# Adjacency, weights and pools of the last two stages of a four-stage graph network loaded earlier, x through two queues

### What is the reference?

```python
x = _layernorm(x + _L0_gnn_ref(x, L0_gnn_H, adj, ...))            # hypergraph attention
x = _layernorm(x + _L1_gnn_ref(x, adj, L1_gnn_Wh, ...))           # 8-head graph attention
x = _layernorm(x + _L2_gnn_ref(x, adj, L2_gnn_intervention_value, L2_gnn_W1, ...))
x = _layernorm(x + _L3_gnn_ref(x, L3_gnn_node_embeddings, adj, L3_gnn_weights_pool, ...))

def _L2_gnn_ref(causal_vars, adj_matrix, intervention_value, W1, b1, W2, b2, intervention_idx):
    v = causal_vars.at[:, intervention_idx].set(intervention_value)
    for _ in range(3):
        effects = jnp.einsum('nm,bmd->bnd', adj_matrix, v)
        h = jnp.concatenate([v, effects], axis=-1)
        h = jax.nn.relu(jnp.einsum('bnk,dk->bnd', h, W1) + b1)
        v = jnp.einsum('bnk,dk->bnd', h, W2) + b2
    return v

def _L3_gnn_ref(x, node_embeddings, lap, weights_pool, bias_pool):
    apt = jax.nn.softmax(jax.nn.relu(node_embeddings @ node_embeddings.T), axis=1)
    # supports: I, lap, 2 lap^2 - I, apt
    weights = jnp.einsum('nd,dkio->nkio', node_embeddings, weights_pool)
    bias = node_embeddings @ bias_pool
    x_g = jnp.einsum('knm,bmc->bknc', supports, x)
    return jnp.einsum('bnki,nkio->bno', jnp.transpose(x_g, (0, 2, 1, 3)), weights) + bias
```

### What was edited?

The transposed adjacency gets one buffer (`matrix`), used by both last stages and laid over `graph`. The attention stage loads it, with the causal weights laid over `fence`, after its last mask. The causal stage loads the Chebyshev embeddings and pools. In both last stages half of the tiles of x are issued by ScalarE. `relu` and `probs` of the Chebyshev stage lie in the scratch buffer too.

```diff
-def multi_head_gat(nc, bank, io, weighted, x_in, x_out):
+def causal_weights(scratch):
+
+    return (scratch[0:C, 0:3 * P].rearrange("c (i n) -> c i n", n=P), scratch[:, 3 * P:3 * P + 1], scratch[:, 3 * P + 1:3 * P + 2],
+            scratch[:, 4 * P:5 * P])
+
+
+def multi_head_gat(nc, bank, io, adjT_dram, weighted, graph, matrix, scratch, x_in, x_out):
...
-        graph = sb("g_graph", [P, NT, N])
-        fence = sb("g_fence", [P, NT, N], BF16)
+        fence = scratch[:, :].bitcast(BF16).rearrange("p (t n) -> p t n", n=N)
...
+                sp.wait_ge(e["g_masked"], NT * index(LAST + 1))
+                w_stage, b1, b2, b2_row = causal_weights(scratch)
+                for k in range(2):
+                    half = slice(k * C, (k + 1) * C)
+                    for i, src in enumerate((io["L2_gnn_W1"][:, 0:C], io["L2_gnn_W1"][:, C:2 * C], io["L2_gnn_W2"])):
+                        sp.dma_start(w_stage[:, i, half], src).then_inc(e["g_next_loaded"], 16)
+                    sp.dma_start(b1[half, :], io["L2_gnn_b1"].rearrange("(c o) -> c o", o=1)).then_inc(e["g_next_loaded"], 16)
+                    sp.dma_start(b2[half, :], io["L2_gnn_b2"].rearrange("(c o) -> c o", o=1)).then_inc(e["g_next_loaded"], 16)
+                    sp.dma_start(b2_row[:, half], io["L2_gnn_b2"].partition_broadcast(P)).then_inc(e["g_next_loaded"], 16)
+                sp.dma_start(matrix[:, :, :].bitcast(F32), adjT_dram.rearrange("(t p) n -> p t n", p=P)).then_inc(e["g_next_loaded"], 16)
                 sp.wait_ge(e["g_norm"], 7 * BATCH)
                 for f in range(2):
                     sp.dma_start(x_out[BATCH - 1].rearrange("(f j p) c -> f p j c", f=2, p=P)[f], y[:, :, f, :]).then_inc(e["g_stored"], 16)
                 sp.wait_ge(e["g_stored"], 32 * BATCH)
+                sp.wait_ge(e["g_next_loaded"], 16 * 13)
...
-def causal_steps(nc, bank, io, adjT_dram, weighted, x_in, x_out):
+def causal_steps(nc, bank, io, weighted, matrix, scratch, chebyshev, x_in, x_out):
...
-        adjT_short = sb("c_adjT", [P, NT, N], F32R)
+        adjT_short = matrix
         adjT = adjT_short[:, :, :].bitcast(F32)
         ident = sb("c_ident", [P, P])
-        w_stage = sb("c_w_stage", [C, 3, P])
+        w_stage, b1, b2, b2_row = causal_weights(scratch)
+        embed2, pool_w, pool_b = chebyshev
...
-                for t in range(NT):
+                for t in range(0, NT, 2):
                     sp.dma_start(x_rows[:, t, :, :], xr[:, t, :, :]).then_inc(e["c_x_loaded"], 16)
-                for k in range(2):
-                    half = slice(k * C, (k + 1) * C)
-                    for i, src in enumerate((io["L2_gnn_W1"][:, 0:C], io["L2_gnn_W1"][:, C:2 * C], io["L2_gnn_W2"])):
-                        sp.dma_start(w_stage[:, i, half], src).then_inc(e["c_w_loaded"], 16)
-                    sp.dma_start(b1[half, :], io["L2_gnn_b1"].rearrange("(c o) -> c o", o=1)).then_inc(e["c_w_loaded"], 16)
-                    sp.dma_start(b2[half, :], io["L2_gnn_b2"].rearrange("(c o) -> c o", o=1)).then_inc(e["c_w_loaded"], 16)
-                    sp.dma_start(b2_row[:, half], io["L2_gnn_b2"].partition_broadcast(P)).then_inc(e["c_w_loaded"], 16)
                 sp.wait_ge(e["c_w_zeroed"], 2)
                 for k in range(2):
                     half = slice(k * C, (k + 1) * C)
                     sp.dma_start(w2_rows[half, half], io["L2_gnn_W2"]).then_inc(e["c_w_loaded"], 16)
                 sp.wait_ge(e["c_v0_loaded"], 16)
                 sp.dma_start(v_first[0:1, :, :], io["L2_gnn_intervention_value"].unsqueeze(1).broadcast_to([1, BATCH, C])).then_inc(e["c_intervened"], 16)
-                sp.dma_start(adjT, adjT_dram.rearrange("(t p) n -> p t n", p=P)).then_inc(e["c_adj_loaded"], 16)
+                sp.wait_ge(e["c_next_zeroed"], 1)
+                D = io["L3_gnn_node_embeddings"].shape[1]
+                for m in range(2):
+                    sp.dma_start(embed2[:, :, m * QUAD:m * QUAD + D], io["L3_gnn_node_embeddings"].rearrange("(t p) d -> p t d", p=P)).then_inc(e["c_next_loaded"], 16)
+                sp.dma_start(pool_b[:, :], io["L3_gnn_bias_pool"]).then_inc(e["c_next_loaded"], 16)
+                for k in range(4):
+                    sp.dma_start(pool_w[(k % 2) * C:(k % 2 + 1) * C, k // 2, :, :],
+                                 io["L3_gnn_weights_pool"][:, k, :, :].rearrange("d i o -> i d o")).then_inc(e["c_next_loaded"], 16)
                 out_rows = x_out.rearrange("b (t p) c -> b p t c", p=P)
                 for p in range(PAIRS):
...
                 sp.wait_ge(e["c_stored"], 32 * PAIRS)
+                sp.wait_ge(e["c_next_loaded"], 16 * 7)
...
-                pe.wait_ge(e["c_w_loaded"], 16 * 14)
...
+                pe.wait_ge(e["c_w_loaded"], 16 * 2)
...
-                pe.wait_ge(e["c_adj_loaded"], 16)
...
+                xr = x_in.rearrange("b (t p) c -> p t b c", p=P)
+                for t in range(1, NT, 2):
+                    nc.scalar.dma_start(x_rows[:, t, :, :], xr[:, t, :, :]).then_inc(e["c_x_loaded"], 16)
...
+                nc.gpsimd.memset(embed2[:, :, :], 0.0).then_inc(e["c_next_zeroed"], 1)
...
-def adaptive_chebyshev(nc, bank, io, adjT_dram, weighted, x_in, x_out):
+def adaptive_chebyshev(nc, bank, io, weighted, matrix, scratch, loaded, x_in, x_out):
...
-        relu = sb("k_relu", [P, N])
-        probs = [sb(f"k_probs{k}", [P, N]) for k in range(2)]
+        relu = scratch[:, 0:N]
+        probs = [scratch[:, (k + 1) * N:(k + 2) * N] for k in range(2)]
...
-                sp.wait_ge(e["k_e_zeroed"], 1)
-                for m in range(2):
-                    sp.dma_start(embed2[:, :, m * QUAD:m * QUAD + D], io["L3_gnn_node_embeddings"].rearrange("(t p) d -> p t d", p=P)).then_inc(e["k_e_loaded"], 16)
-                sp.dma_start(pool_b[:, :], io["L3_gnn_bias_pool"]).then_inc(e["k_b_loaded"], 16)
-                for t in range(NT):
+                for t in range(0, NT, 2):
                     sp.dma_start(g01[:, t, :, 0, :], x_in.rearrange("b (t p) c -> p t b c", p=P)[:, t, :, :]).then_inc(e["k_x_loaded"], 16)
-                sp.dma_start(adjT, adjT_dram.rearrange("(t p) n -> p t n", p=P)).then_inc(e["k_adj_loaded"], 16)
-                for k in range(4):
-                    sp.dma_start(pool_w[(k % 2) * C:(k % 2 + 1) * C, k // 2, :, :],
-                                 io["L3_gnn_weights_pool"][:, k, :, :].rearrange("d i o -> i d o")).then_inc(e["k_w_loaded"], 16)
...
-                pe.wait_ge(e["k_e_loaded"], 32)
...
-                pe.wait_ge(e["k_b_loaded"], 16)
...
-                            pe.wait_ge(e["k_adj_loaded"], 16)
...
-                pe.wait_ge(e["k_w_loaded"], 16 * 4)
...
+                for t in range(1, NT, 2):
+                    nc.scalar.dma_start(g01[:, t, :, 0, :], x_in.rearrange("b (t p) c -> p t b c", p=P)[:, t, :, :]).then_inc(e["k_x_loaded"], 16)
...
-        multi_head_gat(nc, bank, io, weighted, x1, x2)
-        causal_steps(nc, bank, io, adjT, weighted, x2, x3)
-        adaptive_chebyshev(nc, bank, io, adjT, weighted, x3, out)
+        with nc.sbuf_tensor("graph", [P, NT, N], F32) as graph:
+            pass
+        matrix = ctx.enter_context(nc.sbuf_tensor("matrix", [P, NT, N], F32R))
+        scratch = ctx.enter_context(nc.sbuf_tensor("scratch", [P, NT * HN], F32))
+        multi_head_gat(nc, bank, io, adjT, weighted, graph, matrix, scratch, x1, x2)
+        D = io["L3_gnn_node_embeddings"].shape[1]
+        embed2 = ctx.enter_context(nc.sbuf_tensor("embed2", [P, NT, QUAD + D], F32))
+        pool_w = ctx.enter_context(nc.sbuf_tensor("pool_w", [P, 2, D, C], F32))
+        pool_b = ctx.enter_context(nc.sbuf_tensor("pool_b", [D, C], F32))
+        causal_steps(nc, bank, io, weighted, matrix, scratch, (embed2, pool_w, pool_b), x2, x3)
+        adaptive_chebyshev(nc, bank, io, weighted, matrix, scratch, (embed2, pool_w, pool_b), x3, out)
```

More of the change, by code:

```diff
@@ L1091, in multi_head_gat @@
                          "g_part_copied g_hidden g_hT_ready g_hT_copied g_h_stored g_h_loaded g_o_ready g_o_copied "
-                         "g_o_leaky g_norm g_reduced g_stored g_graphed")
+                         "g_o_leaky g_norm g_reduced g_stored g_graphed g_next_loaded")
         X_LOADS, V_LOADS = 32, 64
@@ L1603, in causal_steps @@
         w_two = sb("c_w_two", [P, 2, P])
-        b1 = sb("c_b1", [P, 1])
-        b2 = sb("c_b2", [P, 1])
         b1_two = sb("c_b1_two", [P, 1])
-        b2_row = sb("c_b2_row", [P, P])
         row_bias = sb("c_row_bias", [P, 2, P])
@@ L1629, in columns @@
             return v[:, :, 2 * p:2 * p + 2, :].rearrange("p t b c -> p t (b c)")
-        e = events(bank, "c_w_loaded c_adj_loaded c_v0_loaded c_x_loaded c_zeroed c_ident_ready c_w_zeroed c_half_ready c_bias_zeroed "
+        e = events(bank, "c_w_loaded c_next_zeroed c_next_loaded c_v0_loaded c_x_loaded c_zeroed c_ident_ready c_w_zeroed c_half_ready c_bias_zeroed "
```

(9 more changed lines are left out.)

### What does the profiler show before the change?

The page is one execution under the profiler, slowest core; times in us unless marked ns, Lnnn a source line. Parts: engine busy times, 40 slices in busy tenths (PEclk is TensorE's granted clock), DMA queues, the critical chain, the costliest instruction groups (busy, mean ns, idle before and its releaser), DMA issues. The chain is left out here.

```text
span 3096.2 us, 66367 instructions
## 1 busy us (share of the span) xinstructions
PE 2672.9 (86%) x27587; PEld 1201.2 (39%) x27587; DVE 2413.5 (78%) x2730; ACT 2002.8 (65%) x2747; POOL 2011.7 (65%) x1476
## 2 busy tenths in 40 slices
PE   5878878878659999999999999999999759599997
PEld 3212222211124444444444444444444347374443
DVE  5798988989749898999889998999989411331998
ACT  3788887878637887888878878788888411220110
POOL 0688888888737778878778787887878523300000
PEclk7989999999879999999999999999999879699999
DMA  4000000000040020020200202002010130400000
GB/s 133 8 1 8 1 11 4 8 8 8 14 106 2 2 30 8 2 40 2 39 2 2 39 2 39 2 2 39 2 22 2 22 92 1 117 8 1 4 11 14
DMA packets 178949, 66.35 MB, mean 21 GB/s; under 512 B 165074, under 2 KB 174546, under 8 KB 178642
## 3 DMA queue, kind: packets, MB, share of 16 engines
q1 hardware_dynamic: 177058, 61.83, 9.9%
q10 hardware_dynamic: 1584, 0.20, 0.0%
HBM read 47.33 MB, written 14.68 MB: 20 GB/s over the span
## 5 line engine op out<-in xcount | busy, mean ns | idle before, releaser
L1528 DVE CUSTOM_DVE_ANT_0 g_tile<-g_ps_s,g_fence 128x1024 f32<-128x1024 f32 x576 | 705.3, 1225 | 164.1 <-PE g_ps_s L1162 95.4
L1540 DVE STREAM_TRANSPOSE g_turned<-g_tile 128x1024 f32<-128x1024 f32 x576 | 714.4, 1240 | 2.0 <-POOL g_tile L1465 1.5
L1319 ACT ACTIVATE g_tile<-g_tile,g_least 128x1024 f32<-128x1024 f32 x576 | 658.8, 1145 | 74.1 <-DVE g_least L1528 74.1
L1465 POOL TENSOR_TENSOR g_tile<-g_tile,g_row_inv 128x1024 f32<-128x1024 f32 x360 | 682.9, 1897 | 28.2
L333 POOL TENSOR_TENSOR h_weighted<-h_elu,h_coef 128x1024 f32<-128x1024 f32 x256 | 605.8, 2373 | 114.5 <-DVE h_elu L942 102.9
L1162 PE MATMUL g_ps_s<-g_x_fold,g_query 64*128 64x512 f32 x2048 | 567.7, 639 | 11.3 <-DVE g_least L1528 10.2
L1194 PE MATMUL g_ps_m<-g_turned,g_x_value 32*64 32x256 f32 x16384 | 525.1, 383 | 22.0 <-issue 18.1
L1459 POOL TENSOR_TENSOR g_row_inv<-g_row_sum,g_minus_one 128x1 f32<-128x1 f32 x576 | 322.1, 560 | 285.7 <-ACT g_tile L1319 284.0
L1194 PEld LDWEIGHTS g_ps_m<-g_turned,g_x_value 32*64 32x64 f32 x16384 | 343.5, 131 | 305.9 <-issue 264.0
L546 PE MATMUL h_ps_c<-h_hT,h_pick 64*64 64x512 f32 x2048 | 290.3, 638 | 148.7 <-DVE h_shifted L917 148.4
L917 DVE SCALAR_TENSOR_TENSOR h_shifted<-h_ps_c,h_agg,h_beta 128x1024 f32<-128x1024 f32 x256 | 327.4, 1279 | 53.6 <-PE h_ps_c L546 45.5
(11 more groups left out here) (343 smaller groups left out, 3118.7 us busy)
## 6 DMA issues: line engine op xcount, KB each, us to landing
g_x_value<-x SPq DMA_DIRECT2D x32, 256.0 KB, 6.2
g_h_value<-g_hidden SPq DMA_DIRECT2D x32, 256.0 KB, 5.8
h_weighted<-in_adj SPq DMA_DIRECT2D x8, 512.0 KB, 10.2
adjT<-h_adjT SPq DMA_DIRECT2D x8, 512.0 KB, 5.8
g_graph<-in_adj SPq DMA_DIRECT2D x8, 512.0 KB, 7.7
c_adjT<-adjT SPq DMA_DIRECT2D x1, 4096.0 KB, 14.0
k_adjT<-adjT SPq DMA_DIRECT2D x1, 4096.0 KB, 16.2
h_x_rows<-in_x SPq DMA_DIRECT2D x10, 256.0 KB, 3.8
```

The lines of the kernel that those rows point to most:

```text
L1319: nc.scalar.activation(tile[k][:, :], tile[k][:, :], ACT.Exp, bias=least[k][:, :], scale=-1.0, accum_out=row_sum[k][:, :]).then_inc(e["g_p ...
L1465: nc.gpsimd.tensor_tensor(tile[k][:, :], tile[k][:, :], row_inv[k][:, :].broadcast_to([P, N]), ALU.mult).then_inc(e["g_scaled_pool"], 1)
L1528: nc.vector.tensor_tensor_reduce(out=tile[k][:, :], in0=ps_s[n % 2][:, :], in1=fence[:, i, :], scale=1.0, scalar=-LOWEST, op0=ALU.add, op1 ...
L1540: nc.vector.transpose(turned[index(u) % 2][:, :, i, :], tile[n % SLOTS][:, :].rearrange("p (m n) -> p m n", n=ROWS)).then_inc(e["g_turned" ...
```

### How fast was the old version?

| | us |
|---|---|
| three runs | 3100.36, 3097.07, 3097.53 (median 3097.53) |
| the profiled execution, its time and its span | 3097.98, 3096.2 |

### What was predicted before the run?

The prediction took TensorE's idle waits for loads in two gaps as what the change acts on, with DMA engines limiting x in the Chebyshev stage. It summed 8.5 - 2 + 3 = 9.5 us, giving 3088 us, range 3083 to 3093.

### What happened to the run time?

| | median us | lowest to highest | runs |
|---|---|---|---|
| before | 3105.21 | 3097.07 to 3108.82 | 20 |
| after | 3097.51 | 3089.63 to 3103.89 | 20 |

The account below looks back on a forecast made before the run.

Parts of the forecast that it names:

- the same sum: Whole kernel: 8.5 us at the causal stage, less 2 at attention's end, plus 3 in the Chebyshev stage: 9.5 us gained.
- That wait will end about 8.5 us sooner.: Ahead of the causal stage: TensorE's wait ends near 2501 instead of 2508.7, three transposes (0.55 us) go; gain about 8.5 us.
- a way to no gain: 4 MB hold attention up 4 to 5 us, intervention row lands only near 2504; total near 3095; no separate chance given.
- The adjacency was no late wait there, so its removal adds nothing.: Causal stage: the adjacency load was no late wait, so taking it out of the stage adds nothing.
- 4 MB ahead of the last stores of y cost about 2 us.: Attention stage's end: last stores queue behind the 4 MB, landing near 2489, so the block ends about 2 us later.
- The Chebyshev stage gains about 3 us.: Chebyshev stage's start: x lands 3 to 4 us sooner, GpSimd's split moves with it; gain about 3 us.
- ScalarE's issues would delay TensorE's own chain only a little: Chebyshev stage: TensorE's chain before the split starts earlier as embeddings are there, ScalarE's issues delaying it a little; unsized.

Follow-up runs that it names:

- two other executions with the same order of loads: Changed kernel with all x of the Chebyshev stage, or all x of the causal stage, issued by SyncE: 3102.31 and 3098.71 us, one execution each.
- the run with 6.15 us: Changed kernel with the causal stage's x on one queue and the adjacency loaded there: median 3099.9 us, ratio 0.9985 against before.

### Why the level was missed and the difference was not

The prediction was 3088 us, between 3083 and 3093; the kernel took 3097.51. **The step that failed for the level is its starting value:** 9.5 us were taken off 3097.53, the median of three runs, and over 20 runs the kernel before is at 3105.21, spread from 3097.07 to 3108.82. Two other sets of 13 runs of it, made with the experiments, had medians of 3099.95 and 3106.14. From 3105.21 the same sum gives 3095.7. The difference, 7.7 us or 0.22%, is of the size forecast, but its terms mostly were not. Between the two profiles the start of the causal stage gained 8.6 us (forecast 8.5, met by two errors), the attention stage's end lost 2.0 (forecast 2) and the Chebyshev stage gained 0.6 (forecast 3); with 0.1 lost elsewhere that is 7.0. Part of the spread lies ahead of the change: two profiles of the unchanged kernel issue the attention stage's last stores of its output y at 2485.49 and 2488.91 us, and have 610.71 and 610.79 us left.

**Main cause.** The gain comes from the start of the causal stage: twelve small weight loads no longer stand in SyncE's queue between x and the intervention row, which TensorE waits for. The time from the stage's first instruction to the first turn of x, TensorE's first transpose, fell from 20.04 to 14.20 us. With the twelve loads alone put back it was 19.19 us. With only them moved in the attention and causal stages (x on one queue and the adjacency loaded late, as before) it was 13.39 us. To the end of the kernel they are worth less than that wait. Put back, they cost 3.3 us (604 us behind the last stores of y became 607), as the attention stage then ends 2.0 us sooner. Moved alone they gained 3.9 of the 7.0 us, with an idle time ahead of the products that was 2.2 us longer than before the change.

**"That wait will end about 8.5 us sooner."** It ended 5.8 us sooner (the prediction's own figures, 7.7 and 0.55, give 8.25). The row is not issued right behind x, as the prediction has it: two loads of W2 stand between, and they took 3.00 us to issue. It let TensorE start 14.20 us into the stage where the prediction had 11.9 (2501 us against 2489.1), and that is 2503.3 us on the time scale of before, near the 2504 that it named as a way to no gain. The second queue doesn't shorten the wait: with all of x on one queue it was 13.26 us, with two 14.20. x moved at 218 GB/s both times with the DMA engines busy throughout, and four issues took SyncE 6.31 us where eight had taken 7.69. The Trainium skill says the same in "DMA: Bandwidth & Descriptors", section "Issuing engines are not separate DMA queues": loads started by different engines run on the same 16 DMA engines, so more issuers save only issue time. The trace agrees: SyncE reached the row's issue 1 us sooner in the stage (9.81 us against 10.80), and the row then took 1.9 us longer to arrive.

**"The adjacency was no late wait there, so its removal adds nothing."** This step failed, though its reason holds: the 4 MB landed near 2521.7 us, before TensorE came to them at 2522.4. From the first turn of x to the first matmul with the adjacency it took 17.31 us instead of 20.04. TensorE idled 2.16 us ahead of the products instead of 3.99, and then ran its first four matmuls in 1.99 us instead of 3.44, at a granted clock of 1.00 where it had been 0.50. With the adjacency and its wait back in the causal stage both were as before (4.20 and 3.60 us), though its load had landed 2.4 us ahead of the gap. What differs in the traces is a transfer of 16 KB on the instruction queue: without the wait in front of the branch it starts 0.25 us before the gap, with it 1.1 us or more into the gap, and the first product starts 1.5 to 1.64 us behind its end each time. That points to the wait ahead of the branch and not to the 4 MB; no run separates them. The wait for x (5.8) and this gap (2.7) together gave 8.6 us, against 8.5 forecast, by two errors that cancelled: luck.

**"4 MB ahead of the last stores of y cost about 2 us."** Right in the profile of the changed kernel: from the issue of those stores to the causal stage's first instruction 3.65 us became 5.65, and it was 3.67 and 3.64 us when the 4 MB were moved to the next stage or were issued 8.5 us sooner in their own. It can cost more. In two other executions with the same order of loads the last layer norm came 2.8 us sooner and the stage's end didn't: it came 8.37 and 8.95 us after the stores, and 16.6 us after the issue of the 4 MB as ever. That is 4.7 and 5.3 us more than before the change, about the 4 to 5 us that the prediction named as a way to no gain. How many of the 20 runs were such isn't known. With the 4 MB alone moved back 604.34 us were left behind the stores, 0.62 more than with the whole change, so the early adjacency is worth next to nothing.

**"The Chebyshev stage gains about 3 us."** It gained 1.1 at the first hop, and 0.6 of that went again to a hop of 6.20 us instead of 5.60, at a mean granted clock of 0.60 instead of 0.68. x did land 2.7 us sooner, where 3 to 4 were forecast. The step that failed is that ScalarE's issues would delay TensorE's own chain only a little: its four loads of x took it 5.83 us, and the copy of the transposed embeddings that TensorE waited for came at 5.89 us of the stage, as late as before (5.73), though its input was ready 3 us sooner. TensorE had had 1.96 us to spare against GpSimd's split of x and now started its chain 0.85 us later in the stage (13.31 us against 12.46), and 1.96 - 0.85 = 1.1 is what was gained. With x on SyncE alone the copy came at 2.64 us, TensorE's chain started at 8.44 and the first hop at 32.31 us instead of 33.21; the split of x was then the bound. Between the end of the copy and the chain's start 6.4 us passed after the change, 5.7 before and 4.8 with x on SyncE alone; what sets them was not tested, but here too a 16 KB transfer on the instruction queue ends 1.4 to 1.6 us ahead of that start in all eight profiles.

### What carries over to other kernels?

Look for what stands in the queue in front of the one small load that an engine waits for. Moving twelve loads away, 8.1 us of issues, shortened the wait by 5 to 7 us. Spreading the large loads over a second issuer shortened no wait here, as the DMA engines were busy throughout, and it took 5 to 6 us of the second engine's time. A large load placed ahead of a stage's last stores needs its whole duration to fit before them, in the executions where the stores come soonest too. A range for a kernel's time has to hold the spread of the baseline, and three runs don't show it.

### What did the runs show of the hardware that was not expected?

- Four loads of 256 KB (x in 256-byte pieces) issued by ScalarE took 5.83 us of its time while the DMA engines were busy throughout, and kept a ready copy waiting. On SyncE one such issue took from 0.42 to 1.32 us, and two loads of 16 KB behind x took 3.00 us to issue, against 1.10 us in the kernel before, where they stood behind other small loads.
- Ahead of the branch to the products TensorE idled 2.16 to 2.62 us in four executions without a wait in front of the branch, and 3.85 to 6.15 us in four with one whose load had landed 0.8 to 2.4 us ahead of the idle time. In all eight a 16 KB transfer on the instruction queue ended 1.48 to 1.64 us ahead of the first product, and its start and its duration (0.92 to 1.52 us) account for the differences. Whose instructions it held no view shows; why it started as late as 3.00 us into the gap in the run with 6.15 us stays open. Loads of 256-byte pieces were on their way there, but they were in the run with 4.20 us too.
- The granted clock was 0.50 at the first products in the four executions in which TensorE had idled 3.85 to 6.15 us ahead of them, and 1.00 after idle times of 2.16 and 2.62 us. It is no full explanation: with the causal x on one queue the gap was 2.17 us and the clock was 0.62 from 2526 to 2528 us all the same.
- The same loads of x moved at 252 GB/s before (2492 to 2499 us) and at 218 after, on one queue as on two. The reason was not looked for.
